# Writing the top-k selection on ScalarE, as Relu(x + 1) in two halves, in place of VectorE's comparison

## Chip, cores and metric

The kernel runs on one core of a Trainium2 chip. The metric is the device time of one execution in microseconds (us). Before the change the median of three runs is 3046.05 us (3039.1 to 3046.14). The profiled execution took 3044.01 us; its span, from the first instruction to the last, is 3041.8 us.

## What is computed

Four sequences of 2048 tokens of width 256 go through a layer norm, an attention with 16 heads of 16, and a small feed-forward part; both results are added to the input. For every token only 64 of the first 1920 tokens take part in the attention (those with the highest index score) and, beside them, the last 128 tokens (the window).

```
idx_scores = relu(einsum('bse,bae->bsa', q_idx, k_idx))   # 1920 per token
_, top_idx = top_k(idx_scores, 64)
scores_assoc = einsum('bhsd,bhskd->bhsk', q, k[top_idx]) * scale
weights = softmax(concatenate([scores_assoc, scores_work]))
out = weights[..., :64] @ v[top_idx] + weights[..., 64:] @ v_work
```

The kernel gathers nothing: it scores all keys and adds a very large negative number to the scores of the keys that are left out, so that their exponential is zero.

## The kernel before

The 8192 tokens are worked off in 16 chunks of 512, a chunk in 4 tiles of 128. **Phase one** (the first matmul of phase two starts at 456.1 us) computes norms, projections and the feed-forward part, one block `k` per chunk, with eight numbered slots in a block in which selection work for the first tiles is done beside. **Phase two** is the attention. A chunk has 64 steps: four quads of heads by 16 tiles of keys. Sixteen steps are called a window here (`WINDOW_STEPS`), and one tile of tokens of a later chunk is selected per window.

In one step of phase two the engines do this, each in its own order:

- TensorE writes the exclusion (L1217, `exclude_diag` times the mask) and the scores of four heads (L1309) into two of three rotating PSUM buffers ("turns"), then multiplies the previous step's probabilities with the values (`weigh_values`, L1260), and then does the step's job, if it has one: a window job (L271), a norm, a turn, a projection. The jobs share one PSUM bank, `misc`: each waits until the one before it has been read by VectorE. In steps 11 and 15 of a window it also fills a "pair" of index scores (L1204), which takes a turn of its own.
- ScalarE writes two exponentials of 1024 columns (L1096); once per quad it saves `outs` (L1069), and in steps 11 and 15 it reads out the pair with Relu (`drain_pair`, L1078), whose first part waits until the buffer's older tile has been selected.
- VectorE first reads the step's job (`drain_window`, L286, and others) and then does one operation of the selection (`topk_op`). Sixteen of these make a tile's selection: eight times `max` (L345) and `match_replace` (L347, writes -1 over the eight found). They run eight steps ahead (`TOPK_AHEAD`), so a tile's last one stands in step 7 of a window, and behind it, in the same step, the seventeenth, L353: `left_out` becomes 1 where the score is at least 0, and 0 where it is -1.
- SyncE waits for `left_out` and turns it into the mask tile with a transposing DMA (`turn_mask`, L335). There is one `left_out`, so the next tile's L353 waits for that DMA. A chunk's masks are read from the first step of the next chunk.

Tiles 0 to 3 are selected in phase one; L353 has a slot of its own there, the seventeenth of each tile. The order of all engines is written out by the program; nothing is planned at run time.

Of the kernel before, what the change touches and what calls it, by code (L numbers as in the profile page):

```python
# [7 lines left out]
TOPK, WINDOW, INDEX_DIM = 64, 128, 64  # L8
FFN_M, FFN_INNER = 64, 16
EPS = 1e-5  # L10
P = 128

TOKENS = BATCH * SEQ
CHUNK = 512
CHUNKS = TOKENS // CHUNK
TILES = CHUNK // P
CC = DIM // P
ASSOC = SEQ - WINDOW
# [23 lines left out]
WINDOW_STEPS = STEPS // TILES  # L42
# [54 lines left out]

INDEX_LEAD, TOPK_LEAD, TOPK_AHEAD, MASK_LEAD = 6, 4, 8, 4
INDEX_PIECES = 4
PIECE = ASSOC // INDEX_PIECES  # L100
PRO_JOBS = INDEX_LEAD * INDEX_PIECES + TILES * QUADS + 1

# [19 lines left out]
def pair_at(chunk, s):  # L122

    t, r = divmod(s, WINDOW_STEPS)
    if r in PAIR_STEPS and TILES * chunk + t + INDEX_LEAD < TOKENS // P:
        return t, PAIR_STEPS.index(r)
    return None
# [20 lines left out]
def early_slots():  # L148
# [3 lines left out]
    for g, first in enumerate((17, 27)):  # L152
        for i in range(INDEX_PIECES):
            at[first + i] = ("index", g, i)
# [10 lines left out]
FIRST_SLOT, FIRST_OP = 2, 21  # L165
OPS = 2 * (TOPK // 8) + 1
# [5 lines left out]
def pro_job(kind, g, i=0):  # L172

    return EARLY_ORDER.index((kind, g, i))
# [10 lines left out]
class Shared:  # L185
# [137 lines left out]
    def drain_index(self, act, count, tile, p, i):  # L323

        act.wait_ge(self.misc_filled, count + 1)
        if i == 0 and tile >= 2:
            act.wait_ge(self.topk_done, tile - 1)
        self.nc.scalar.activation(self.index_scores[p][:, i * PIECE:(i + 1) * PIECE], self.misc[:, 0:PIECE], mybir.ActivationFunctionType.Relu)\
            .then_inc(self.misc_drained, 1)

    def turn_mask(self, sp, tile, masks_u):

        sp.wait_ge(self.topk_done, tile + 1)
        at = tile % TILES * P
        sp.dma_start(masks_u[:, :, at:at + P], self.left_out[:, :], transpose=True).then_inc(self.masks_turned, 16)  # L335

    def topk_op(self, dve, tile, p, r, scored_by=None):

        if r < 2 * (TOPK // 8):
            if r == 0:  # L340
                dve.wait_ge(*scored_by)
            else:
                dve.wait_ge(self.topk_step, 2 * (TOPK // 8) * tile + r)
            if r % 2 == 0:
                self.nc.vector.max(self.top8[:, :], self.index_scores[p][:, :]).then_inc(self.topk_step, 1)  # L345
            else:
                self.nc.vector.match_replace(self.index_scores[p][:, :], self.top8[:, :], self.index_scores[p][:, :], -1.0)\  # L347
                    .then_inc(self.topk_step, 1)
        else:
            dve.wait_ge(self.topk_step, 2 * (TOPK // 8) * (tile + 1))  # L350
            if tile > 0:
                dve.wait_ge(self.masks_turned, 16 * tile)
            self.nc.vector.tensor_scalar(self.left_out[:, :], self.index_scores[p][:, :], 0.0, None, mybir.AluOpType.is_ge)\  # L353
                .then_inc(self.topk_done, 1)

# [27 lines left out]
def phase_one(nc, select, x_rows, wq, bq, wk, bk, wv, bv, wo, bo, wqi, bqi, wki, bki, Win, bin_, W1, b1, W2, b2,  # L385
# [18 lines left out]
    with ExitStack() as ctx:  # L404
# [68 lines left out]

        TURNS = (7, 9, 11, 14)

        def slot(k, point):

# [127 lines left out]
        def _(act):  # L607
# [22 lines left out]
            def beside(k, point):  # L630

                if slot(k, point) in EARLY_SLOTS:
                    kind, g, i = EARLY_SLOTS[slot(k, point)]
                    if kind == "index":
                        select.drain_index(act, pro_job(kind, g, i), g, g % 2, i)

            def block_of(k, m, u):
                for c in range(CC):
# [45 lines left out]
        def _(dve):  # L684
# [72 lines left out]
            def beside(k, point):  # L757

                if 0 <= slot(k, point) - FIRST_OP < TOPK_LEAD * OPS + TOPK_AHEAD:
                    g, r = divmod(slot(k, point) - FIRST_OP, OPS)  # L760
                    select.topk_op(dve, g, g % 2, r, (select.misc_drained, pro_job("index", g, 3) + 1))

            def block_of(k, m, u):
                drain_early(k, 0)
# [166 lines left out]
def phase_two(nc, select, q_parts, k_parts, values, index_qk, residual, out_rows,  # L931
# [8 lines left out]
    with ExitStack() as ctx:  # L940
# [120 lines left out]
        @block.scalar  # L1061
        def _(act):
            def save_outs(n, q):
                act.wait_ge(probs_used, quad_used(n, q))

                if n > 0:
                    last_use = job_position(n, "norm", q) if q < QUADS - CC else job_position(n, "proj", 1)
                    act.wait_ge(misc_filled, jobs_before(n) + last_use + 1)
                nc.scalar.activation(heads_out[:, q], outs[:, :], ACT.Copy).then_inc(outs_saved, 1)  # L1069

            def drain_pair(n, t, i):

                turn, p = pair_turn(n, t, i), t % 2
                act.wait_ge(scored, turn + 1)
                if i == 0:
                    act.wait_ge(select.topk_done, TILES * n + t + INDEX_LEAD - 1)
                buf = turn_buf(turn)
                nc.scalar.activation(  # L1078
                    select.index_scores[p][:, :].rearrange("p (a c) -> p a c", a=2)[:, :, i * PIECE:(i + 1) * PIECE],
                    scores[:, buf * 2 * CHUNK:(buf + 1) * 2 * CHUNK].rearrange("p (a c) -> p a c", a=2)[:, :, 0:PIECE],  # L1080
                    ACT.Relu).then_inc(exps_done, 1)

            act.wait_ge(tables_ready, 1)
            act.sem_inc(exps_done, SCORE_BUFS)
            act.sem_inc(outs_saved, SAVED)
            for m in range(CHUNKS // 2):
                for u in range(2):
                    n = 2 * m + u
                    for s in range(STEPS):
                        for h in range(2):  # L1090
                            turn = turns_before(n, s) + h
                            act.wait_ge(scored, turn + 1)
                            if h == 0:
                                act.wait_ge(probs_used, STEPS * n + s + 1)
                            buf = turn_buf(turn)
                            nc.scalar.activation(probs[s % 2][:, 2 * h:2 * h + 2],  # L1096
                                                 scores[:, buf * 2 * CHUNK:(buf + 1) * 2 * CHUNK]
                                                 .rearrange("p (a s) -> p a s", a=2), ACT.Exp).then_inc(exps_done, 1)
                        if s % KEY_TILES == 0 and s > 0:
                            save_outs(n, s // KEY_TILES - 1)  # L1100
                        if pair_at(n, s):
                            drain_pair(n, *pair_at(n, s))
                    save_outs(n, QUADS - 1)

        @block.vector
        def _(dve):
# [28 lines left out]
            for m in range(CHUNKS // 2):  # L1135
                for u in range(2):
                    n = 2 * m + u
# [12 lines left out]
                    for s in range(STEPS):  # L1150
                        if s in JOBS[n]:
                            pos, kind, arg = JOBS[n][s]
                            count = jobs_before(n) + pos
                            if kind == "norm":
                                drain_norm(count, QUADS * (n - 1) + arg, arg)
                            elif kind == "turn":
                                drain_turn(count, arg)
                            elif kind == "proj":
                                drain_proj(count, n, arg)
                            elif kind == "window":  # L1160
                                select.drain_window(dve, count, *arg)
                            elif kind == "shift":

                                dve.wait_ge(shift_loaded[u], 16 * SHIFT_LOADS * (m + 1))
                                dve.wait_ge(misc_filled, count + 1)
                                select.split_shift(dve, split_step, 2 * (n + 1), misc_drained, count, shift_split)
                        t, r = divmod(s + TOPK_AHEAD, WINDOW_STEPS)
                        tile, p = TILES * n + t + TOPK_LEAD, (t + TOPK_LEAD) % 2
                        if tile >= TOKENS // P:
                            continue  # L1170
                        if t >= 2:
                            scored_by = exps_done, SCORE_BUFS + pair_turn(n, t - 2, 1) + 1
                        elif n > 0:
                            scored_by = exps_done, SCORE_BUFS + pair_turn(n - 1, t + 2, 1) + 1
                        else:
                            scored_by = misc_drained, pro_job("index", INDEX_LEAD - 1, 3) + 1
                        select.topk_op(dve, tile, p, r, scored_by)
                        if r == WINDOW_STEPS - 1:

                            select.topk_op(dve, tile, p, r + 1)  # L1180
            last = jobs_before(CHUNKS)
            for q in range(QUADS):
                drain_norm(last + q, QUADS * (CHUNKS - 1) + q, q)
# [185 lines left out]
```

## Time and profile before

| | |
|---|---|
| median of three runs | 3046.05 us |
| the profiled execution | 3044.01 us, span 3041.8 us |
| TensorE busy | 2924.4 us (96%) |
| VectorE busy | 2695.1 us (89%) |
| ScalarE busy | 2348.6 us (77%) |
| L353, the comparison | 64 times, 74.2 us in all |
| L1096, the exponentials | 2048 times, 1980.5 us in all |
| mean granted TensorE clock | 0.994 |

A busy time is a mean over both phases. A TensorE that counts as busy can still be waiting: the ends of its matmuls are modelled. The lists of waits and the timelines, engine by engine, say more than the shares: in them the idle time before an instruction is given together with what ended it.

### The profile page before, as it was taken

What the parts mean: (1) busy time and instruction counts of PE and PEld (TensorE: products, weight loads), DVE (VectorE), ACT (ScalarE), POOL (GpSimd) and SP (SyncE); (2) the same over time, 40 slices, a digit from 0 to 9 for tenths busy, and PEclk for the clock granted to TensorE, in tenths of its full rate; (3) what the DMA queues carried; (4) which work ended last, traced back from release to release, by engine and by line L of the source; (5) the groups of instructions that cost most, each with busy time, mean ns of one, the idle gap of its engine ahead of it and who ended that gap; (6) DMA issues with size and microseconds to landing.
All of it is one profiled execution on the core that took longest, in us unless ns stands there. A gap on an engine that the chain in (4) does not pass through costs nothing.

```text
span 3041.8 us, 102307 instructions
## 1 busy us (share of the span) xinstructions
PE 2924.4 (96%) x47064; PEld 1080.2 (36%) x47064; DVE 2695.1 (89%) x2541; ACT 2348.6 (77%) x2607; POOL 323.9 (11%) x453
## 2 busy tenths in 40 slices
PE   6888988999999999999999999999999999999998
PEld 3444442333333333333333333333333333333332
DVE  4499967999999999999999999999999999999600
ACT  3545557888888888888888878888888888888886
POOL 3323333000000121000000220000002210000000
PEclk9999999999999999999999999999999999999999
DMA  3657446120212352211113440212123512021100
GB/s 111 159 144 179 138 150 89 16 52 17 52 29 47 73 89 39 42 24 38 38 36 63 73 84 18 45 18 52 29 56 66 90 38 46 18 42 26 23 16 9
DMA packets 284947, 180.38 MB, mean 59 GB/s; under 512 B 179315, under 2 KB 274326, under 8 KB 284502
## 3 DMA queue, kind: packets, MB, share of 16 engines
q1 hardware_dynamic: 268246, 139.97, 21.8%
q0 software_dynamic: 14368, 33.38, 5.8%
q8 instruction: 380, 6.23, 0.9%
q14 instruction: 65, 0.53, 0.1%
q10 hardware_dynamic: 1888, 0.28, 0.1%
HBM read 86.26 MB, written 55.05 MB: 46 GB/s over the span
## 4 chain that ended last, share of the span: by engine, by line
DVE 50%; PE 33%; issue 2%; ACT 0%; DVEq 0%; ACTq 0%
DVE index_scores L347 22%; DVE top L345 21%; PE scores L1309 12%; PE outs L1260 11%; PE scores L1217 4%; DVE maxima L286 4%; PE misc L1240 2%; DVE left_out L353 1%; PE scores L1204 1%; PE misc L1225 1%; PE misc L1231 1%; PE misc L271 0%; DVE normed L1113 0%; ACT probs L1096 0%; DVE shift_rest L295 0%
## 5 line engine op out<-in xcount | busy, mean ns | idle before, releaser
L1096 ACT ACTIVATE probs<-scores 128x1024 f32<-128x1024 f32 x2048 | 1980.5, 1024 | 404.2 <-PE scores L1309 402.4
L345 DVE MAX8 top<-index_scores 128x8 f32<-128x1920 f32 x512 | 1104.5, 2157 | 11.0 <-issue 0.7
L347 DVE MATCH_REPLACE8 index_scores<-top,index_scores 128x1920 f32<-128x1920 f32 x512 | 1097.0, 2143 | 0.0
L1309 PE MATMUL scores<-queries,keys 99*32 99x512 bf16 x16384 | 1074.0, 382 | 0.0
L1260 PE MATMUL outs<-probs,v_sb 128*17 128x512 f32 x8192 | 1063.1, 593 | 6.3 <-issue 4.7
L1309 PEld LDWEIGHTS scores<-queries,keys 99*32 99x32 bf16 x16384 | 350.5, 96 | 476.8 <-issue 252.6
L1217 PE MATMUL scores<-masks,exclude_diag 32*32 32x512 bf16 x15360 | 422.0, 386 | 9.8 <-issue 9.8
L1217 PEld LDWEIGHTS scores<-masks,exclude_diag 32*32 32x32 bf16 x15360 | 133.9, 88 | 557.7 <-ACT probs L1096 446.7
L1260 PEld LDWEIGHTS outs<-probs,v_sb 128*17 128x17 f32 x8192 | 216.3, 98 | 249.6 <-ACT probs L1096 31.9
L286 DVE TENSOR_REDUCE maxima<-misc 128x4 f32<-128x512 f32 x256 | 173.4, 677 | 34.7 <-PE misc L271 32.9
L271 PEld LDWEIGHTS misc<-window_keys,queries 96*32 96x32 bf16 (+1 forms) x3904 | 79.9, 95 | 199.1 <-issue 131.8
L1078 ACT ACTIVATE index_scores<-scores 128x960 f32<-128x960 f32 x116 | 112.6, 970 | 39.9 <-PE scores L1204 39.9
L1111 DVE RECIPROCAL inverse<-misc 128x16 f32<-128x16 f32 x64 | 15.7, 245 | 131.8 <-PE misc L1225 131.8
L271 PE MATMUL misc<-window_keys,queries 96*32 96x128 bf16 (+1 forms) x3904 | 102.3, 219 | 28.7 <-DVE maxima L286 23.2
L1204 PE MATMUL scores<-index_k,index_q 64*128 64x480 f32 x464 | 124.8, 615 | 0.0
L232 POOL DMA_DIRECT2D index_k<-index_qk x8 | 4.2, 527 | 1073.8 <-PE scores L1204 1065.7
L878 PE MATMUL bank<-xnT,wT 128*128 128x512 f32 x256 | 118.2, 605 | 0.0
L256 POOL DMA_DIRECT2D v_sb<-values x182 | 96.2, 537 | 140.2 <-DMA v_sb<-values 85.6
L248 POOL DMA_DIRECT2D keys<-k_parts x84 | 44.3, 529 | 534.0 <-DMA keys<-k_parts 275.8
L662 ACT ACTIVATE keys<-sT,b_c,w_c 128x512 f32<-128x512 f32 x128 | 97.4, 819 | 0.0
L353 DVE TENSOR_SCALAR left_out<-index_scores 128x1920 bf16<-128x1920 f32 x64 | 74.2, 1159 | 2.1
L600 POOL TENSOR_TENSOR parts<-keys,parts 128x512 bf16<-128x512 f32 x64 | 74.1, 1158 | 5.1
(104 smaller groups left out, 1329.1 us busy)
## 6 DMA issues: line engine op xcount, KB each, us to landing
queries<-q_parts SPq DMA_DIRECT2D x96, 256.0 KB, 4.2
keys<-k_parts POOLq DMA_DIRECT2D x84, 256.0 KB, 4.7
q_parts<-parts SPq DMA_DIRECT2D x32, 384.0 KB, 3.3
k_parts<-parts SPq DMA_DIRECT2D x32, 384.0 KB, 2.8
keys<-in_L_attn_x_dram SPq DMA_DIRECT2D x18, 512.0 KB, 3.9
values<-v_out SPq DMA_DIRECT2D x16, 544.0 KB, 5.1
residual<-res SPq DMA_DIRECT2D x16, 512.0 KB, 3.2
y<-residual SPq DMA_DIRECT2D x16, 512.0 KB, 4.6
```

Of the source, the lines that this page charges most:

```text
L271: mm = self.nc.tensor.matmul(self.misc[c:c + width, j * WINDOW:(j + 1) * WINDOW], queries[0:STACK, 4 * q + j, t * P + c:t * P + c + width] ...
L286: self.nc.vector.reduce_max(self.maxima[:, t, 4 * q:4 * q + 4], self.misc[:, :].rearrange("p (h w) -> p h w", h=4), mybir.AxisListType.X). ...
L345: self.nc.vector.max(self.top8[:, :], self.index_scores[p][:, :]).then_inc(self.topk_step, 1)
L347: self.nc.vector.match_replace(self.index_scores[p][:, :], self.top8[:, :], self.index_scores[p][:, :], -1.0)\
L353: self.nc.vector.tensor_scalar(self.left_out[:, :], self.index_scores[p][:, :], 0.0, None, mybir.AluOpType.is_ge)\
L878: mm = nc.tensor.matmul(out_bank(f"{name}{o}")[:, :], wT[:, i, c, o * P:(o + 1) * P], xnT[:, c], start=c == 0, stop=c == CC - 1)
L1078: nc.scalar.activation(select.index_scores[p][:, :].rearrange("p (a c) -> p a c", a=2)[:, :, i * PIECE:(i + 1) * PIECE], scores[:, buf * 2 ...
L1096: nc.scalar.activation(probs[s % 2][:, 2 * h:2 * h + 2], scores[:, buf * 2 * CHUNK:(buf + 1) * 2 * CHUNK] .rearrange("p (a s) -> p a s", a ...
L1204: mm = nc.tensor.matmul(score_bank(turn, half)[:, 0:PIECE], select.index_q[p][rows, :], select.index_k[rows, i * PIECE:(i + 1) * PIECE], s ...
L1217: nc.tensor.matmul(score_bank(turns_before(n, s) + j // 2, j % 2)[to, :], exclude_diag[at, at], masks[u][at, tile, :], start=True, stop=False)
L1260: mm = nc.tensor.matmul(outs[32 * j:32 * j + V_COLS, :], v_sb[:, q, j, kt * V_COLS:(kt + 1) * V_COLS], probs[s % 2][:, j], start=kt == 0, ...
L1309: mm = nc.tensor.matmul(score_bank(turn, j)[c * BLOCK:(c + 1) * BLOCK, :], keys[0:ROWS, head, at:at + BLOCK], queries[u][0:ROWS, head, :], ...
```

## The change

The comparison leaves VectorE. A new `keep_rest` on ScalarE writes `left_out` as Relu(score + 1), in two parts of 960 columns. What was found (-1) becomes 0; the others, whose score is at least 0, become 1 or more. The exclusion multiplies this with -1e30, and the exponential of the sum is zero either way.

In phase two the parts stand behind the exponentials of steps 9 and 10 of a window (`KEEP_STEPS`); the comparison stood in step 7. The first part waits for the tile's last selection operation and for the DMA that turned the tile before. In phase one both parts stand together in one slot per tile, seven slots behind the one in which the comparison stood, VectorE's slot stays empty, and SyncE turns the masks in blocks 8, 10, 12 and 14 in place of 7, 9, 11 and 14. The waits on `topk_done` count two per tile. VectorE's first operation of a tile now also waits for its own last one of the tile before.

```
+KEEP_STEPS = (9, 10)
+KEEPS = len(KEEP_STEPS)
...
     def topk_op(self, dve, tile, p, r, scored_by=None):
...
-            dve.wait_ge(self.topk_step, 2 * (TOPK // 8) * (tile + 1))
-            if tile > 0:
-                dve.wait_ge(self.masks_turned, 16 * tile)
-            self.nc.vector.tensor_scalar(self.left_out[:, :], self.index_scores[p][:, :], 0.0, None, mybir.AluOpType.is_ge)\
-                .then_inc(self.topk_done, 1)
...
+    def keep_rest(self, act, tile, part):
+
+        if part == 0:
+            act.wait_ge(self.topk_step, 2 * (TOPK // 8) * (tile + 1))
+            if tile > 0:
+                act.wait_ge(self.masks_turned, 16 * tile)
+        cols = slice(part * (ASSOC // KEEPS), (part + 1) * (ASSOC // KEEPS))
+        self.nc.scalar.activation(self.left_out[:, cols], self.index_scores[tile % 2][:, cols],
+                                  mybir.ActivationFunctionType.Relu, bias=1.0).then_inc(self.topk_done, 1)
...
-        TURNS = (7, 9, 11, 14)
+        TURNS = (8, 10, 12, 14)
+
+        KEEP_SLOTS = [FIRST_OP + OPS * (g + 1) + 6 for g in range(MASK_LEAD)]
...
+                if slot(k, point) in KEEP_SLOTS:
+                    for part in range(KEEPS):
+                        select.keep_rest(act, KEEP_SLOTS.index(slot(k, point)), part)
...
+                        t, r = divmod(s, WINDOW_STEPS)
+                        if r in KEEP_STEPS and TILES * n + t + MASK_LEAD < TOKENS // P:
+                            select.keep_rest(act, TILES * n + t + MASK_LEAD, KEEP_STEPS.index(r))
...
-                        if r == WINDOW_STEPS - 1:
-
-                            select.topk_op(dve, tile, p, r + 1)
```

## Rows read from the trace of the kernel before

**Rows 1.** The page: its span, and each engine's busy time, share and instructions.

```profile
span 3041.8 us, 102307 instructions
PE 2924.4 (96%) x47064; PEld 1080.2 (36%) x47064; DVE 2695.1 (89%) x2541; ACT 2348.6 (77%) x2607; POOL 323.9 (11%) x453
```

**Rows 2.** ScalarE's timeline, chunk 15: start, us, what, count, idle time before.

```profile
2936.82 1.94 ACT L1096 ACTIVATE probs<-scores 128x1024 f32<-128x1024 f32 x2 [0.26 <-PE scores L1309]
2939.03 1.94 ACT L1096 ACTIVATE probs<-scores 128x1024 f32<-128x1024 f32 x2 [0.27 <-PE scores L1309]
```

**Rows 3.** TensorE's timeline of the same step.

```profile
2937.99 0.43 PE L1217 MATMUL scores<-masks,exclude_diag 32*32 32x512 bf16 x16
2938.36 1.05 PE L1309 MATMUL scores<-queries,keys 99*32 99x512 bf16 x16
2939.23 1.03 PE L1260 MATMUL outs<-probs,v_sb 128*17 128x512 f32 x8
```

**Rows 4.** ScalarE's timeline, chunk 6, steps 9 to 12 of the second window.

```profile
1493.47 1.94 ACT L1096 ACTIVATE probs<-scores 128x1024 f32<-128x1024 f32 x2 [0.49 <-PE scores L1309]
1495.67 1.94 ACT L1096 ACTIVATE probs<-scores 128x1024 f32<-128x1024 f32 x2 [0.26 <-PE scores L1309]
1498.10 1.94 ACT L1096 ACTIVATE probs<-scores 128x1024 f32<-128x1024 f32 x2 [0.49 <-PE scores L1309]
1500.39 0.97 ACT L1078 ACTIVATE index_scores<-scores 128x960 f32<-128x960 f32 x1 [0.35 <-PE scores L1204]
1501.31 1.02 ACT L1096 ACTIVATE probs<-scores 128x1024 f32<-128x1024 f32 x1
```

**Rows 5.** ScalarE's timeline: behind steps 1, 33 and 40 of chunk 6.

```profile
1434.12 1.94 ACT L1096 ACTIVATE probs<-scores 128x1024 f32<-128x1024 f32 x2 [1.29 <-PE scores L1309]
...
1516.45 1.94 ACT L1096 ACTIVATE probs<-scores 128x1024 f32<-128x1024 f32 x2 [1.14 <-PE scores L1309]
...
1533.84 1.94 ACT L1096 ACTIVATE probs<-scores 128x1024 f32<-128x1024 f32 x2 [1.56 <-PE scores L1309]
```

**Rows 6.** ScalarE's timeline: behind step 1 of chunk 15.

```profile
2878.47 1.94 ACT L1096 ACTIVATE probs<-scores 128x1024 f32<-128x1024 f32 x2 [0.85 <-PE scores L1309]
```

**Rows 7.** TensorE's timeline in step 40 of chunk 6.

```profile
1532.47 0.41 PE L271 MATMUL misc<-window_keys,queries 96*32 96x128 bf16 x16 [0.89 <-DVE maxima L286]
```

**Rows 8.** Waits of TensorE's weight loads: us in total, times, longest.

```profile
PEld misc L271 <- DVE maxima L286: 65.7, 62, 2.1
```

**Rows 9.** VectorE's timeline, chunk 6, beside rows 4.

```profile
1494.06 1.16 DVE L353 TENSOR_SCALAR left_out<-index_scores 128x1920 bf16<-128x1920 f32 x1
1495.14 0.68 DVE L286 TENSOR_REDUCE maxima<-misc 128x4 f32<-128x512 f32 x1
```

**Rows 10.** ScalarE's timeline, chunk 6, step 0 of the fourth window.

```profile
1551.32 1.94 ACT L1096 ACTIVATE probs<-scores 128x1024 f32<-128x1024 f32 x2
1553.14 0.60 ACT L1069 ACTIVATE heads_out<-outs 128x512 f32<-128x512 f32 x1
1553.62 1.96 ACT L1096 ACTIVATE probs<-scores 128x1024 f32<-128x1024 f32 x2
```

**Rows 11.** Groups of instructions: busy us, mean ns of one, idle before.

```profile
L662 ACT ACTIVATE keys<-sT,b_c,w_c 128x512 f32<-128x512 f32 x128 | 97.4, 819 | 0.0
...
L656 ACT ACTIVATE squares<-bank,bq_c 128x512 bf16<-128x512 f32 x32 | 21.9, 684 | 0.0
...
L353 DVE TENSOR_SCALAR left_out<-index_scores 128x1920 bf16<-128x1920 f32 x64 | 74.2, 1159 | 2.1
```

**Rows 12.** ScalarE's timeline, chunk 6, step 9 of the fourth window.

```profile
1571.54 1.94 ACT L1096 ACTIVATE probs<-scores 128x1024 f32<-128x1024 f32 x2 [0.27 <-PE scores L1309]
```

**Rows 13.** VectorE's timeline beside it.

```profile
1573.73 1.16 DVE L353 TENSOR_SCALAR left_out<-index_scores 128x1920 bf16<-128x1920 f32 x1
```

**Rows 14.** The mask tiles' 64 transposing DMAs, from issue to landing.

```profile
DMA to landing us min/median/max: 4.1/4.5/8.2
```

**Rows 15.** Phase one: stretch; busy PE, PEld, DVE, ACT, POOL; clock, DMA share, GB/s.

```profile
200.00:400.00 200.00, 179.07 (x620) 89.40 (x618) 195.28 (x277) 113.00 (x186) 75.04 (x72) 0.99 0.63 161
```

More of the change, by code:

```diff
@@ L326, in drain_index @@
         if i == 0 and tile >= 2:
-            act.wait_ge(self.topk_done, tile - 1)
+            act.wait_ge(self.topk_done, KEEPS * (tile - 1))
         self.nc.scalar.activation(self.index_scores[p][:, i * PIECE:(i + 1) * PIECE], self.misc[:, 0:PIECE], mybir.ActivationFunctionType.Relu)\
@@ L331, in turn_mask @@
     def turn_mask(self, sp, tile, masks_u):
-        sp.wait_ge(self.topk_done, tile + 1)
+        sp.wait_ge(self.topk_done, KEEPS * (tile + 1))
         at = tile % TILES * P
@@ L337, in topk_op @@
     def topk_op(self, dve, tile, p, r, scored_by=None):
[L339 to L348, printed above, removed]
-        else:
-            dve.wait_ge(self.topk_step, 2 * (TOPK // 8) * (tile + 1))
+        if r == 0:
+            dve.wait_ge(*scored_by)
+        if tile > 0 or r > 0:
+            dve.wait_ge(self.topk_step, 2 * (TOPK // 8) * tile + r)
+        if r % 2 == 0:
+            self.nc.vector.max(self.top8[:, :], self.index_scores[p][:, :]).then_inc(self.topk_step, 1)
+        else:
+            self.nc.vector.match_replace(self.index_scores[p][:, :], self.top8[:, :], self.index_scores[p][:, :], -1.0)\
+                .then_inc(self.topk_step, 1)
+    def keep_rest(self, act, tile, part):
+        if part == 0:
+            act.wait_ge(self.topk_step, 2 * (TOPK // 8) * (tile + 1))
             if tile > 0:
-                dve.wait_ge(self.masks_turned, 16 * tile)
-            self.nc.vector.tensor_scalar(self.left_out[:, :], self.index_scores[p][:, :], 0.0, None, mybir.AluOpType.is_ge)\
-                .then_inc(self.topk_done, 1)
+                act.wait_ge(self.masks_turned, 16 * tile)
+        cols = slice(part * (ASSOC // KEEPS), (part + 1) * (ASSOC // KEEPS))
+        self.nc.scalar.activation(self.left_out[:, cols], self.index_scores[tile % 2][:, cols],
+                                  mybir.ActivationFunctionType.Relu, bias=1.0).then_inc(self.topk_done, 1)
 def build(nc, x, wq, bq, wk, bk, wv, bv, wo, bo, wqi, bqi, wki, bki, Win, bin_, W1, b1, W2, b2, Wout, bout, out):
@@ L760, in beside @@
                     g, r = divmod(slot(k, point) - FIRST_OP, OPS)
-                    select.topk_op(dve, g, g % 2, r, (select.misc_drained, pro_job("index", g, 3) + 1))
+                    if r < OPS - 1:
+                        select.topk_op(dve, g, g % 2, r, (select.misc_drained, pro_job("index", g, 3) + 1))
             def block_of(k, m, u):
@@ L1075, in drain_pair @@
                 if i == 0:
-                    act.wait_ge(select.topk_done, TILES * n + t + INDEX_LEAD - 1)
+                    act.wait_ge(select.topk_done, KEEPS * (TILES * n + t + INDEX_LEAD - 1))
                 buf = turn_buf(turn)
```

## The prediction

> **What bounds the kernel now.** I read the page first [rows 1]: TensorE 96% busy, VectorE 89%, ScalarE 77%. That makes VectorE look like the bound besides TensorE, and taking 64 operations off it look like a gain. Shares don't decide this, so next I read the timelines of single steps, in which the start-to-start time of the first exponential of a step gives the step's length.
>
> The last chunk has no selection, so it shows the loop of TensorE and ScalarE alone. A step there is 2939.03 - 2936.82 = 2.21 us (most are 2.20) and ScalarE idles 0.27 us in it [rows 2]. TensorE's exclusion starts at 2937.99, which is 0.15 us behind the end of the first exponential (2936.82 + 1.02) whose buffer it needs; the scores follow, and the next step's exponential starts 1.04 us behind the exclusion. 1.02 + 0.15 + 1.04 = 2.21: the plain step is a closed loop, exponential, exclusion, scores, exponential. TensorE itself could do it in some 2.11 us: 0.37 for the exclusion, 0.87 for the scores (from the starts) [rows 3], and two rounds of 0.43 for the values. So neither engine has much to give: 0.1 us on TensorE, and on ScalarE 2.20 less two exponentials at 1.82 from first start to the next instruction [rows 10], 0.38 us.
>
> With selection, chunks 1 to 13 each take 160.7 to 161.7 us, and I laid their 64 steps side by side. Step by step they repeat within 0.01 us nearly everywhere: 2.20 for a plain step, 2.43 with a window job, 2.79 with a norm or turn, 3.21 with a pair [rows 4]. All of these are the loop or TensorE's own work. Only three steps are longer than their like, and there ScalarE's idle time says by how much: step 1, 1.29 against 0.85 in the last chunk, 0.44 us; step 33, 1.14 against the 0.49 of a step with a window job, 0.65; step 40, 1.56 against 0.49, 1.07 [rows 4 to 6]. TensorE stands before a job then, until VectorE has read the one before from the shared bank [rows 7, 8]. Hence VectorE's total cost to the path is 2.16 us of a chunk, however full it is. It is only just a bound: what can be won by relieving it ends there.
>
> **What the change removes.** A comparison lasts 1159 ns [rows 11], and the next instruction starts 1.08 us behind it [rows 9]. Four of them are 4.32 us less of VectorE in a chunk, more than the 2.16. By place: before step 33 one comparison is gone (1.08 against 0.65); before step 40 TensorE would arrive 0.65 earlier and VectorE 1.08 earlier, which alone leaves 0.64 us of the stall, but the later steps 25 and 26 (below) hold TensorE back by 0.9, so it is gone too. Step 1 has three comparisons fewer before it. Over the kernel: step 33 in 15 chunks 9.8 us, step 40 in 15 chunks 16.1, step 1 in the 11 chunks where it is so 4.8 (in three others a stop of TensorE in step 0 that names no engine covers it). Saved in phase two: 30.7 us; after that, VectorE is late nowhere.
>
> In phase one VectorE is busy 195.28 of 200 us [rows 15], the nearest thing to a bound, though TensorE has 179. Four times 1.08 is at most 4.3 us, at least nothing; I take 3. ScalarE has 113 of 200 there, and its two parts per tile lie in that idle time: nothing. If that cover were gone they would cost 8 us. Two parts in one slot stand eight slots behind the selection's last operation, so nothing waits.
>
> **What it adds.** The price of a part. Nearest rows: the pair's Relu reads 960 columns in 0.97 us from PSUM without a pointer for the bias [rows 4]. A bias pointer adds 0.08 (684 ns for 512 columns [rows 11] against 0.60 [rows 10]). From SBUF, with bias and scale pointers, 512 columns take 819 ns [rows 11], 0.055 more than 684 + 80. In a queue an instruction overlaps the next by 0.12 (0.60 becomes 1553.62 - 1553.14 = 0.48 [rows 10]). Lowest: 0.97 - 0.12 = 0.85. Highest, with all of the 819's excess: 0.97 + 0.22 - 0.12 = 1.07. I take 0.96, nearest to the Relu with one pointer.
>
> A step with a part therefore needs 1.82 + 0.96 = 2.78 us of ScalarE. That ScalarE's work really sets a step once it is over 2.20 is seen where it saves `outs`: 1.82 + 0.48 = 2.30 us from 1551.32 to 1553.62, with no idle time [rows 10]. And a loop that is closed doesn't give it back in the next plain step: ScalarE's exponential is then late, and so is the exclusion that waits for it.
>
> By steps of a chunk: step 9 of the first window is 2.79 already (a turn job), nothing; its step 10, 2.20, +0.58. Second and third window: step 9 +0.58, step 10 with a window job 2.43, +0.35 [rows 4]. Fourth: twice +0.58. Sum 5 x 0.58 + 2 x 0.35 = 3.60. A little comes back: the pair step is TensorE's (3.21), TensorE is ahead of ScalarE by now, and the loop through both exponentials there needs 0.91 + 1.02 + 0.15 + 1.04 = 3.12, so 0.09 in each of four windows. Left 3.24 us, in the 15 chunks that select: 48.6 us.
>
> **The page's rules.** The Trainium skill, "ScalarE: Activation LUTs", section "Rules for kernel authors", says to do a relu on VectorE rather than on ScalarE; here the rows say the same of this operation alone (1.16 us on VectorE against two parts of some 1.07 each on ScalarE), though the engine that is nearer to the bound would argue the other way. The skill's "VectorE: DVE Perf Modes", section on the TRN2 errata of SBUF sources, gives ScalarE a fixed extra latency when it reads SBUF, 350 cycles measured where 149 were specified; at 1.2 GHz that is, as an estimate, 0.17 us, where the rows leave 0.055. By it a part would take 1.07 and the sum would be some 12 us higher.
>
> **Other edits.** The masks: a part ends about 1.1 us behind step 10's second exponential, some 2 us later than the comparison did, and the DMA lands at most 8.2 us later [rows 14]; the masks now land at least 5.7 us before the next chunk's first exclusion, so some 3.5 are left: nothing. SyncE's queue behind that wait holds only work of the next window. The new wait on the last operation stands ahead of what is behind it in ScalarE's queue, the next exponentials: the case is a rival below. ScalarE's pair in step 11 waits for its own two parts, long done. In phase one the last mask is turned in block 14 as before.
>
> **The sum.** 48.6 - 30.7 - 3 = +14.9 us on the profiled execution's 3044.0 (a span of 3041.8 and 2.2 around it), 3058.9. The median of the runs is 2 us higher, which is within their spread. I say 3059. With the part at 0.85: 7 steps x 0.11 x 15 = 11.6 less, 3047; at 1.07: 11.6 more, and some 1.2 for the first window's step 9, 3072. With the 4.3 or 0 of phase one the case's own range is 3046 to 3075. Below 0.3% (9 us) a difference can't be told from none.
>
> **Rivals.** (a) *The loop takes the parts in*, faster. ScalarE idles 0.27 to 0.49 us in each step; if TensorE, which has two buffers ready, let it catch up within a window, 16 x 0.3 us would cover 2 x 0.6, and only the gain is left: 3044.0 - 30.7 - 3 = 3010. For it: ScalarE 77% busy. Against it: the loop's sum of 2.21 and the 2.30 of [rows 10]. It decides from the point where TensorE has work that doesn't need the late exponential. 0.14.
> (b) *The two cancel*: parts near 0.85, or half of each excess taken in by steps with jobs: 3044.0 + 24 - 34 = 3034 to 3053. 0.22.
> (c) *The wait replaces the stall*, much slower: ScalarE stands at the first part until VectorE's last operation is done. In the fourth window this one ends at 1573.7 [rows 13] and ScalarE would come at 1571.54 + 1.82 = 1573.36 [rows 12], 0.3 us before. Against it: VectorE is 2 us earlier by then. If VectorE stays as late as now and waits of 0.3 to 1 us arise in half the windows, 30 times 0.65, or the stalls at 33 and 40 stay: 3059 + 20 = 3079 or more. 0.09.
> (d) The change not doing what it says would be table loads for Relu between exponentials; the pair's Relu stands there without one [rows 4], so I leave it out.
>
> The forecast has the remaining 0.55. Slower by over 0.3%: 0.50 of it, all of (c), nothing of (a), 0.01 of (b): 0.60. Within: 0.05 + 0.16 = 0.21. Faster: (a) and some of (b), 0.19. For the range I go down into (b) and part of the way to (a), and up to (c): 3028 to 3080.
>
> **What would show it.** Steps 25, 41, 57 and 58 at 2.78 with no idle time of ScalarE in them; steps 26 and 42 at 2.78, not 2.43; steps 33 and 40 at 2.43; step 1 at 2.79; no idle of ScalarE that names the last match-replace; TensorE's wait for `maxima` near nothing; a chunk of 161.8 us in place of 160.7. Wrong it is if the step behind a part is shorter than 2.20 (a), if a part isn't within 0.85 to 1.07 in pitch, or if ScalarE waits for VectorE (c).

## The result: 0.2% slower, less than half of what was forecast

The changed kernel takes 3047.43 us in the median of 20 runs (3043.04 to 3056.82), the kernel before 3041.53 us in its 20 (3038.64 to 3046.14). The ratio is 1.0021, 95% interval 1.0015 to 1.0027: slower by some 6 us. Forecast were 14.9 us. The time lies in the range given, and the sign is right, but the size is not. By the bound of 9 us that the prediction itself named, it belongs to the class "within 0.3%", to which I had given 0.21. The forecast of 3059 was added up from the profiled execution's 3044.0, which is 2.5 us above the median of the 20 runs; so it was also measured from a place that is a little too high.

The page of the changed kernel, its span, its busy times, and the head of the chain that ended last:

```profile
span 3051.0 us, 102434 instructions
PE 2954.1 (97%) x47064; PEld 1091.4 (36%) x47064; DVE 2630.9 (86%) x2477; ACT 2448.2 (80%) x2735; POOL 322.9 (11%) x453
...
PE 71%; ACT 8%; issue 3%; DVE 3%; DVEq 0%; ACTq 0%
```

and the same head for the kernel before:

```profile
DVE 50%; PE 33%; issue 2%; ACT 0%; DVEq 0%; ACTq 0%
```

Against [rows 1] VectorE has 64 us less to do and ScalarE 100 us more. The chain has turned over: before, half of it ran through VectorE, now 3%, and 8% run through ScalarE, 5% in the exponentials and 3% in the new parts. That half of the chain lay on VectorE did not mean that half of the time could be won there. The groups of the changed kernel (busy us, mean ns, idle before):

```profile
L1090 ACT ACTIVATE index_scores<-scores 128x960 f32<-128x960 f32 x116 | 114.8, 990 | 20.1 <-PE scores L1216 20.1
L359 ACT ACTIVATE left_out<-index_scores 128x960 bf16<-128x960 f32 x128 | 129.0, 1012 | 0.3 <-DVE index_scores L349 0.3
```

A part lasts 1.01 us; ScalarE waited 0.3 us in all for VectorE in front of parts. The timeline of ScalarE over steps 25 to 28 of chunk 6 is the stretch that answers to [rows 4]:

```profile
1501.18 1.94 ACT L1108 ACTIVATE probs<-scores 128x1024 f32<-128x1024 f32 x2 [0.49 <-PE scores L1321]
1503.01 1.00 ACT L359 ACTIVATE left_out<-index_scores 128x960 bf16<-128x960 f32 x1
1503.90 1.94 ACT L1108 ACTIVATE probs<-scores 128x1024 f32<-128x1024 f32 x2
1505.71 1.02 ACT L359 ACTIVATE left_out<-index_scores 128x960 bf16<-128x960 f32 x1
1506.60 1.96 ACT L1108 ACTIVATE probs<-scores 128x1024 f32<-128x1024 f32 x2
1508.41 1.01 ACT L1090 ACTIVATE index_scores<-scores 128x960 f32<-128x960 f32 x1
1509.62 1.94 ACT L1108 ACTIVATE probs<-scores 128x1024 f32<-128x1024 f32 x2 [0.20 <-PE scores L1321]
```

Steps 25 and 26 are 2.72 and 2.70 us with no idle time of ScalarE (before: 2.20 and 2.43), and the pair step 27 is 3.02 (before: 3.21). In chunk 14 the third and fourth window have no pairs, so that there a plain step stands behind the parts, and it is shorter than 2.20: 2.11 us in step 43, whose first exponential starts the last of these rows (the next step's starts at 2837.31), and 2.08 in step 59.

```profile
2834.31 1.03 ACT L359 ACTIVATE left_out<-index_scores 128x960 bf16<-128x960 f32 x1
2835.20 4.04 ACT L1108 ACTIVATE probs<-scores 128x1024 f32<-128x1024 f32 x4
```

Steps 33 and 40 end like this:

```profile
1524.12 1.03 ACT L1108 ACTIVATE probs<-scores 128x1024 f32<-128x1024 f32 x1 [0.49 <-PE scores L1321]
...
1540.44 1.03 ACT L1108 ACTIVATE probs<-scores 128x1024 f32<-128x1024 f32 x1 [0.49 <-PE scores L1321]
```

0.49 in place of 1.14 and 1.56 [rows 5]: both stalls are gone. TensorE's weight loads still wait for `maxima` in phase two, 18.8 us in 30 waits of at most 0.7 (before: 61.9 in 60), but steps 33 and 40 are as long as any other with a window job, so these waits no longer lengthen a step. The whole balance of a chunk, by the start-to-start times of its steps (medians over chunks 1 to 13; but for step 1 in a few chunks they repeat within 0.02 us), is:

| step | before | after | |
|---|---|---|---|
| 1 | 3.23 | 2.79 | -0.44 |
| 33, 40 | 3.08, 3.50 | 2.43, 2.43 | -1.72 |
| 10; 25, 41, 57; 58 | 2.20 | 2.72 (58: 2.70) | +2.58 |
| 26, 42 | 2.43 | 2.70 | +0.54 |
| 11, 27, 43, 59 | 3.21 | 3.00, then 3.02 | -0.78 |
| sum | 160.73 | 160.91 | +0.18 |

In the two profiled executions the span grew by 9.2 us: 5.7 until the first exponential of phase two (457.9 to 463.6 us), 5.1 in the first 15 chunks, and -1.5 in the rest. Chunks 1 to 13 differ by the steps' 0.16 to 0.19 each, except three with a stop of TensorE that names no engine (0.5 to 0.8) and chunk 6 (0.3); chunk 0 has 0.6 and chunk 14, without the pairs of its third and fourth window, 0.7. Whether the 5.7 belongs to the change was the first question for the chip.

### The profile page after: what moved, and what is told of

The parts are those of the page before. It is cut to its first block, busy times and chain, and to the rows that moved or that the text cites. A ratio compares the mean times of both kernels' runs of the same rounds, so it can differ in the third digit from the quotient of the medians.

```text
span 3051.0 us, 102434 instructions
## 1 busy us (share of the span) xinstructions
PE 2954.1 (97%) x47064; PEld 1091.4 (36%) x47064; DVE 2630.9 (86%) x2477; ACT 2448.2 (80%) x2735; POOL 322.9 (11%) x453
## 4 chain that ended last, share of the span: by engine, by line
PE 71%; ACT 8%; issue 3%; DVE 3%; DVEq 0%; ACTq 0%
PE scores L1321 28%; PE outs L1272 25%; PE scores L1229 10%; ACT probs L1108 5%; ACT left_out L359 3%; PE scores L1216 2%; PE misc L1252 2%; PE misc L274 1%; PE misc L1237 1%; DVE index_scores L349 1%; DVE top L347 1%; PE misc L1243 1%; DVE maxima L289 0%; PE misc L282 0%; DVE normed L1128 0%
## 5 line engine op out<-in xcount | busy, mean ns | idle before, releaser
L1229 PE MATMUL scores<-masks,exclude_diag 32*32 32x512 bf16 x15360 | 454.4, 385 | 13.2 <-issue 10.3
L1229 PEld LDWEIGHTS scores<-masks,exclude_diag 32*32 32x32 bf16 x15360 | 142.5, 88 | 584.7 <-ACT probs L1108 456.4
L359 ACT ACTIVATE left_out<-index_scores 128x960 bf16<-128x960 f32 x128 | 129.0, 1012 | 0.3 <-DVE index_scores L349 0.3
L1143 DVE TENSOR_TENSOR y<-misc,y 128x512 f32<-128x512 f32 x32 | 22.1, 691 | 68.2 <-PE misc L1252 68.2
```

The lines of the kernel that those rows point to most:

```text
L359: self.nc.scalar.activation(self.left_out[:, cols], self.index_scores[tile % 2][:, cols], mybir.ActivationFunctionType.Relu, bias=1.0).the ...
L1229: nc.tensor.matmul(score_bank(turns_before(n, s) + j // 2, j % 2)[to, :], exclude_diag[at, at], masks[u][at, tile, :], start=True, stop=False)
```

## The experiments

The theory behind them (A): every step has a price by itself, and a chunk is the sum. A part costs what two exponentials and the part take over the step as it was; a comparison taken off VectorE pays only where VectorE keeps TensorE waiting. The rivals are named with each run. In all ratios the kernel before ran on the same chip.

**Phase one set back.**

```
-        TURNS = (8, 10, 12, 14)
-        KEEP_SLOTS = [FIRST_OP + OPS * (g + 1) + 6 for g in range(MASK_LEAD)]
+        TURNS = (7, 9, 11, 14)
+        KEEP_SLOTS = []
...
+                    else:
+                        select.compare(dve, g, g % 2)
```

`compare` is the old comparison on VectorE, counting two on `topk_done`.

> Phase one as before the change (VectorE's comparison in its slot, masks turned in blocks 7, 9, 11, 14), phase two as changed. Theory A (the two ScalarE parts in one slot are not hidden in phase one; the profile of the changed kernel starts phase two 5.7 us later): phase two starts at about 458 us again and the time falls 2 to 6 us below the changed kernel's 3047.4, to about 3043. Rival B (the later start was the scatter of one execution): start within 2 us of the changed kernel's 463.6, time 3047. Steps of phase two in both: 2.72 us where a part stands, 3.02 for the pair step behind them, 160.9 us a chunk.

Measured: 3049.23 us, ratio 1.0019 (1.0008 to 1.0029). Its phase two (its first exponential) starts at 459.4 us, a chunk takes 160.9. Theory A's forecast of a time lower by 2 to 6 us isn't borne out: the ratio is the changed kernel's, 1.0021, though the width of the interval would leave room for 2 or 3 us. The start of phase two moves by as much from one profile to another: 452.8 to 459.4 us among the programs of this study that have phase one as before, 456.1 to 463.6 among those that have it as changed. Each was profiled once, so what of it belongs to the program and what to the single execution is not shown.

**Phase two set back.** The parts stay in phase one, and VectorE compares in phase two:

```
-                        if r in KEEP_STEPS and TILES * n + t + MASK_LEAD < TOKENS // P:
+                        if r in KEEP_STEPS and t in KEEP_WINDOWS and TILES * n + t + MASK_LEAD < TOKENS // P:
...
+                        if r == WINDOW_STEPS - 1 and t % TILES not in KEEP_WINDOWS:
+                            select.compare(dve, tile, p)
```

with `KEEP_WINDOWS = ()`.

> Phase one as changed (two ScalarE parts in one slot), phase two as before (VectorE's comparison in step 7). Theory A: phase one loses 2 to 6 us, 3044 to 3047 against 3041.5 before. Rival B: 3041.5. The step of my prediction (phase one gains 3 us): 3038.5. Steps of phase two as before: 160.7 us a chunk with the stalls in steps 1, 33 and 40.

Measured: 3044.8 us, ratio 1.0008 (0.9999 to 1.0017), phase two starts at 456.4 us. A detail that I had not foreseen: the stalls are a little longer here than before (3.34, 3.14 and 3.51 us in steps 1, 33 and 40), 0.18 us a chunk. VectorE's comparisons last the same but start later behind the tile's last selection operation: 2.18 us behind its start before (this first row and 1494.06 in [rows 9]), 2.23 here (2.24 in most chunks):

```profile
1491.88 2.14 DVE L347 MATCH_REPLACE8 index_scores<-top,index_scores 128x1920 f32<-128x1920 f32 x1
...
1492.30 2.14 DVE L350 MATCH_REPLACE8 index_scores<-top,index_scores 128x1920 f32<-128x1920 f32 x1
1494.53 1.16 DVE L358 TENSOR_SCALAR left_out<-index_scores 128x1920 bf16<-128x1920 f32 x1
```

That is what step 33 loses; why the comparison starts later is open. It holds for every run below in which VectorE still compares in phase two. In 15 chunks the 0.18 are 2.7 us, as much as this run loses in all; so the phase one of the change costs nothing that can be told from none and brings nothing that can be told from none, within some 3 us either way. The two runs together leave the loss in phase two.

**One window only.** The parts in the second window, VectorE's comparison everywhere else: phase one set back as above, and

```
+KEEP_WINDOWS = (1,)
```

> ScalarE writes the selection only in the second window of a chunk (steps 25 and 26); in the other three, and in phase one, VectorE compares as before. Theory A (a part costs 0.52 in a plain step and 0.27 beside a window job, the pair step gives 0.19 back, and VectorE's stalls in steps 33 and 40, 1.72 us together, need only one comparison less and TensorE's 0.6 us delay): a chunk is 160.7 + 0.60 - 1.68 = 159.6 us, the time 3041.5 - 16 = 3025. Step 1 keeps its 0.44. Rival C (each comparison moved costs what it brings, about +0.05 us a window as in the changed kernel): 3042.

Measured: 3022.84 us, ratio 0.9934 (0.9922 to 0.9947). ScalarE's timeline behind steps 25, 26 and 27, and behind step 40:

```profile
1484.93 1.94 ACT L1119 ACTIVATE probs<-scores 128x1024 f32<-128x1024 f32 x2
1486.74 1.02 ACT L368 ACTIVATE left_out<-index_scores 128x960 bf16<-128x960 f32 x1
1487.63 1.96 ACT L1119 ACTIVATE probs<-scores 128x1024 f32<-128x1024 f32 x2
1489.44 1.01 ACT L1101 ACTIVATE index_scores<-scores 128x960 f32<-128x960 f32 x1
1490.65 1.03 ACT L1119 ACTIVATE probs<-scores 128x1024 f32<-128x1024 f32 x1 [0.20 <-PE scores L1334]
...
1521.47 1.02 ACT L1119 ACTIVATE probs<-scores 128x1024 f32<-128x1024 f32 x1 [0.49 <-PE scores L1334]
```

A chunk is 159.65 us where 159.6 was expected; both long stalls are gone with one comparison less, and the price is paid in one window. Rival C is out. This kernel beats both, the one before by 0.66%. Of the 20 us, 15 are in the chunks by the two profiles and 5 in an earlier start of phase two, which the change doesn't explain; so 0.5% is what the steps show. The stall of step 1 is still there.

**Next to no comparison in phase two.** To price VectorE's share alone, the kernel leaves out the writing of the selection: VectorE compares 8 of the 1920 columns, and ScalarE has no parts.

```
+                            select.compare(dve, tile, p, slice(0, 8))
```

> Before's kernel with the comparison of phase two cut to 8 of 1920 columns on VectorE and no part on ScalarE (the masks of all later tiles are stale: left out is the writing of the selection). It prices what VectorE's comparison costs the path. Theory A: the stalls of steps 1, 33 and 40 go and nothing is added, 158.6 us a chunk, 3041.5 - 30.7 = 3011. Rival D (VectorE still stalls TensorE somewhere, or another wait takes its place): above 3020.

Measured: 3020.99 us, ratio 0.9932 (0.9919 to 0.9944). A chunk is 159.36 us, not 158.6. TensorE and ScalarE in step 40:

```profile
1522.16 0.41 PE L275 MATMUL misc<-window_keys,queries 96*32 96x128 bf16 x16 [0.60 <-DVE maxima L290]
```

```profile
1523.53 1.03 ACT L1119 ACTIVATE probs<-scores 128x1024 f32<-128x1024 f32 x1 [1.27 <-PE scores L1334]
```

The stalls of steps 1 and 33 are gone, in step 40 0.79 us are left. Rival D is right in this: VectorE still comes too late there, once TensorE is not held back by anything else. The prediction had reckoned that 0.64 us would be left without a delay of TensorE, and here that delay is missing. A part of the 0.79 is the comparison of 8 columns itself, which isn't free. VectorE here, then in the changed kernel, in both from a tile's last selection operation to the next window job:

```profile
1482.51 2.14 DVE L350 MATCH_REPLACE8 index_scores<-top,index_scores 128x1920 f32<-128x1920 f32 x1
1484.74 0.17 DVE L358 TENSOR_SCALAR left_out<-index_scores 128x8 bf16<-128x8 f32 x1
1484.82 0.68 DVE L290 TENSOR_REDUCE maxima<-misc 128x4 f32<-128x512 f32 x1
...
1499.59 2.14 DVE L349 MATCH_REPLACE8 index_scores<-top,index_scores 128x1920 f32<-128x1920 f32 x1
1501.65 0.68 DVE L289 TENSOR_REDUCE maxima<-misc 128x4 f32<-128x512 f32 x1
```

From start to start that is 2.31 us here and 2.06 with no comparison; before the change it was 3.26 (1491.88 to 1495.14). So this run saves 0.95 us ahead of both stalls, and the prediction's sum by place gives 1.07 + 0.65 - 0.95 = 0.77 for step 40, where 0.79 is measured. With no comparison at all, which no run shows, the estimate by the same rows is 1.72 - 1.20 = 0.52 us. It also tells why one window does nearly as well as this (159.65 us a chunk against 159.36): the 0.60 us that the parts cost in that window take the place of a stall that would be there anyhow. That kernel's chunk is the longer one by 0.29 us, since its stall of step 1 remains.

**The last window only** (`KEEP_WINDOWS = (3,)`).

> ScalarE writes the selection only in the fourth window of a chunk (steps 57 and 58); VectorE compares in the other three and in phase one. Theory A (it depends on the place): 0.52 + 0.50 - 0.19 = 0.83 us added, only the 0.44 of step 1 saved, the stalls of steps 33 and 40 stay: 161.1 us a chunk, 6 us slower than before, 3048. Rival C (any one comparison taken off VectorE brings the same 20 us as in the second window): 3023.

Measured: 3059.6 us, ratio 1.0064 (1.0050 to 1.0078). A chunk is 161.6 us, 0.5 more than theory A gave, and chunk 14 takes 5.4 us more than before (its steps 57 and 59 are 5.17 and 4.11 us long). ScalarE's timeline in steps 57 and 58 of chunk 6, then of chunk 14, and VectorE's beside the latter:

```profile
1574.57 1.94 ACT L1119 ACTIVATE probs<-scores 128x1024 f32<-128x1024 f32 x2 [0.27 <-PE scores L1334]
1576.82 1.00 ACT L368 ACTIVATE left_out<-index_scores 128x960 bf16<-128x960 f32 x1 [0.31 <-DVE index_scores L350]
1577.73 1.92 ACT L1119 ACTIVATE probs<-scores 128x1024 f32<-128x1024 f32 x2
...
2867.72 1.94 ACT L1119 ACTIVATE probs<-scores 128x1024 f32<-128x1024 f32 x2 [0.26 <-PE scores L1334]
2871.98 1.00 ACT L368 ACTIVATE left_out<-index_scores 128x960 bf16<-128x960 f32 x1 [2.32 <-DVE index_scores L350]
2872.89 1.92 ACT L1119 ACTIVATE probs<-scores 128x1024 f32<-128x1024 f32 x2
```

```profile
2869.80 2.14 DVE L350 MATCH_REPLACE8 index_scores<-top,index_scores 128x1920 f32<-128x1920 f32 x1
```

The last selection operation ends at 2871.94, and the part starts at 2871.98, with the exponentials of the next step behind it. This is the prediction's rival (c) at work: with the first comparisons of the chunk still on VectorE, that engine is as late as before when ScalarE comes to step 57, and the step becomes 3.16 us rather than 2.72. In the changed kernel, where the comparisons before are gone, it happens once in the whole run, in chunk 14, with 0.28 us. By the two profiles the chunks take 20.3 us more in all, and the ratio says 19.

**The first window only** (`KEEP_WINDOWS = (0,)`).

> ScalarE writes the selection only in the first window of a chunk (steps 9 and 10), VectorE in the others and in phase one. Theory A: VectorE waits for TensorE at the projections of steps 12 and 14 anyway, so the comparison before them costs nothing and all three stalls stay; 0.52 - 0.21 = 0.31 us are added: 161.0 us a chunk, 5 us slower than before, about 3046. Rival C (a comparison less brings 20 us wherever it stood): 3022.

Measured: 3051.92 us, ratio 1.0035 (1.0021 to 1.0048), a chunk 161.21 us. ScalarE behind step 33:

```profile
1518.99 1.03 ACT L1119 ACTIVATE probs<-scores 128x1024 f32<-128x1024 f32 x1 [1.20 <-PE scores L1334]
```

The stall is as long as ever (1.20, before 1.14): a comparison that stands ahead of steps 12 and 14, where VectorE waits for TensorE's projections, costs nothing and brings nothing when it goes. The steps are as expected but for 0.17 us, the longer stalls of the run with phase two set back. The time is 5.9 us above the 3046 expected; those 0.17 are 2.6 us of it in 15 chunks, and the rest is open.

**Two windows** (`KEEP_WINDOWS = (1, 2)`).

> ScalarE in the second and third window, VectorE in the first and fourth and in phase one. Theory A, by adding: the one window's 159.65 us, and 0.52 + 0.27 - 0.19 = 0.60 for the third window, less the 0.44 of step 1: 159.8 us a chunk, 2 to 3 us slower than the one window alone, 3025. Rival F (the steps' prices don't add up, ScalarE waits for VectorE in step 41 as it did in step 57 in the fourth window alone): over 160.2 us a chunk, 3031 or more.

Measured: 3032.68 us, ratio 0.9971 (0.9960 to 0.9982). A chunk is 159.76 us, where 159.8 was the sum, and ScalarE doesn't wait for VectorE, so rival F's mechanism is out by the trace. The time is nevertheless the one that F gave, 3031 or more, and not theory A's 3025: the whole is 10 us above the one window, where the steps account for some 2. The rest lies outside the repeating steps (in the profiles 5.2 us in the start of phase two, and some 2 in the first steps of chunk 7), and its cause is open.

**The pair one step later.** Jobs where they were, `PAIR_STEPS = (12, 15)`: behind the parts now stands a plain step.

> The changed kernel with the first pair of index scores in step 12 in place of 11, jobs where they were, so that a plain step (27, 43, 59) stands behind the two parts. Theory L (my prediction: exponential, exclusion, scores is a closed loop of 2.20 us): these steps are 2.20 and nothing comes back in them. Theory T (TensorE's own 2.20 us sets a plain step, and the loop through the exponential is shorter, about 2.08, because half of the exclusion is done ahead of it): TensorE, held back by ScalarE in step 10, is ahead and the steps are 2.08 to 2.12, a chunk some 0.3 us shorter, 4 us in all.

Measured: 3056.42 us, ratio 1.0053 (1.0036 to 1.0070). ScalarE and TensorE over steps 26 and 27:

```profile
1502.02 1.02 ACT L359 ACTIVATE left_out<-index_scores 128x960 bf16<-128x960 f32 x1
1502.91 4.04 ACT L1108 ACTIVATE probs<-scores 128x1024 f32<-128x1024 f32 x4
1507.30 0.97 ACT L1090 ACTIVATE index_scores<-scores 128x960 f32<-128x960 f32 x1 [0.35 <-PE scores L1216]
```

```profile
1503.46 0.95 PE L1229 MATMUL scores<-masks,exclude_diag 32*32 32x512 bf16 x16
1504.34 1.05 PE L1321 MATMUL scores<-queries,keys 99*32 99x512 bf16 x16
```

Four exponentials follow each other in 4.04 us, that is a step of 2.10, in the first window 2.08. Theory T holds, theory L, the prediction's, falls. The exclusion shows how: its 16 matmuls are spread over 0.95 us here where a plain step has 0.43 [rows 3]. The half whose buffer is free runs ahead, the other half waits for the late exponential, and the scores start 0.88 us behind the first half. The part of the theory that forecast the time (4 us less) misses: the pair step, no longer behind the parts, is 3.21 again, and in step 12 of the first window it adds itself to a projection (5.07 us for 3.93). A chunk is 161.4 us.

**The bias.** The part as `Relu` with no bias; the kernel then doesn't leave out scores of exactly 0.

> The changed kernel's part without the bias of 1 (Relu(x); scores of exactly 0 are then not left out). Price of the bias: if it is read through a pointer, as the projections' is (0.08 us), a part falls from 1.01 to 0.93 us and the steps with parts from 2.72 to 2.64; if the constant costs nothing, both stay.

A single execution took 3048.99 us; a part lasts 1012 ns, exactly as with the bias, and the steps are 2.72 and 2.70. The constant costs nothing, and the 0.04 us by which a part is longer than the pair's 0.97 [rows 4] is not the bias's. In like places, behind an idle time of ScalarE, a part takes 1.00 (1576.82 in the run with the last window only) and a pair 0.97, so some 0.03 can be the source's, SBUF in place of PSUM. But the recorded length changes with the place as well: a pair that follows a part at once takes 1.01 (1508.41 above).

**Six small parts.** `KEEP_STEPS = (9, 10, 11, 12, 13, 14)`, `PAIR_STEPS = (14, 15)`, phase one set back; some window jobs move with the pairs.

> Six parts of 320 columns behind steps 9 to 14 in place of two of 960, both pairs in steps 14 and 15, window jobs also in step 11, phase one as before the change. Estimate of a part from 0.60 us for 512 and 1.01 for 960 columns: about 0.44 us, 0.32 to 0.38 in a queue, so exponentials and part take 2.14 to 2.20 us, no more than a plain step. Theory A: no step is lengthened, VectorE's stall of step 40 keeps some 0.8 us as without any comparison, a chunk is 159.4 us, 3020. Rival E (every insertion between exponentials delays TensorE whatever its size): steps of 2.4 and more, above 3040.

Measured: 3062.7 us, ratio 1.0084 (1.0069 to 1.0099). ScalarE at steps 57 and 58 of chunk 6, and TensorE at the chunk's end:

```profile
1581.46 0.47 ACT L367 ACTIVATE left_out<-index_scores 128x320 bf16<-128x320 f32 x1
1581.84 1.94 ACT L1118 ACTIVATE probs<-scores 128x1024 f32<-128x1024 f32 x2
1583.66 0.47 ACT L367 ACTIVATE left_out<-index_scores 128x320 bf16<-128x320 f32 x1
1584.04 1.94 ACT L1118 ACTIVATE probs<-scores 128x1024 f32<-128x1024 f32 x2
```

```profile
1598.37 0.44 PE L1239 MATMUL scores<-masks,exclude_diag 32*32 32x512 bf16 x16 [1.43 <-DMA masks<-left_out]
```

Two verdicts. The small parts are free in a plain step: steps 57 to 61, each with one, are 2.20 us, so rival E's mechanism is out, and what a part costs is its excess over the step, not its being there. But the run is the slowest of all, 3062.7 us where theory A gave 3020. Pair and part in step 14 of a window cost 1.44 us of a step that was 1.82 (3.26), where the pair alone cost 1.01 in step 11; and the selection is done so late (step 62) that the masks' DMA makes the next chunk wait, 15 times, 18.7 us in all. A cover that I had called nothing, the masks' time to land, is real when it is gone.

## Why the prediction went wrong, step by step

- **VectorE's cost to the path, 2.16 us a chunk.** Right for the changed kernel (steps 1, 33 and 40 at 2.79, 2.43, 2.43), and so was the argument by place. What is left of the stall of step 40 without TensorE's delay was put at 0.64 us; 0.79 is measured with a comparison of 8 columns still there, and 0.52 is the estimate with none. A comparison's absence is worth 1.20 us ahead of a job, not 1.08.
- **The price of a part, 0.96 us.** The failed term. From the start of a part to the next exponential it is 0.89 (1503.01 to 1503.90). I had added 0.08 for a bias pointer; the run without a bias shows that this constant costs nothing. With it gone the rows give 0.97 + 0.055 - 0.12 = 0.90 (of the 0.055 for the read from SBUF some 0.03 is seen). A step with a part is 2.72 and 2.70 us, not 2.78. In a chunk that is 3.12 for 3.60, and in 15 chunks 7.2 us of the sum. The number lay in the range given, in its lower part.
- **What the pair step gives back, 0.09 us.** The second failed term: 0.21 in the first window, 0.19 in each other, 0.78 a chunk for 0.36, in 15 chunks 6.3 us of the sum.
- **The closed loop.** The reasoning behind that term was wrong. I read the exclusion's 0.15 us behind the exponential as what sets a plain step. The loop is shorter, 2.08 to 2.10 us, as the pair one step later shows, since TensorE can do half of the exclusion ahead; 2.20 is TensorE's own. So a delay of ScalarE is given back, 0.1 us in a plain step and 0.2 in a pair step. A step behind a part shorter than 2.20 was the sign that I had named for rival (a), and it came: that rival is right in kind, but the loop takes in 0.1 to 0.2 us a window and not 0.3 a step. My own sum for TensorE, 2.11, lacked 0.1 us between the fp32 matmuls of the values and the exclusion.
- **Phase one, 3 us won.** Not borne out: with phase one alone changed the ratio is 1.0008 (0.9999 to 1.0017), which the longer stalls explain, and a gain of 3 us is at the very edge of what that leaves. A VectorE that is 98% busy was not proof that it sets the end there; what takes the 4.3 us back I did not show.
- **The wait (c).** Rightly left out for the changed kernel (0.3 us in all), and real in a kernel close to it, with the parts in the last window alone.
- **The page's rules.** The fixed extra latency of SBUF sources in the Trainium skill, "VectorE: DVE Perf Modes", section on the TRN2 errata, was taken by me from its measured 350 against 149 cycles, as an estimate of 0.17 us. The traces don't show that much. The same section's table, 224 and 172 cycles of fixed cost for ScalarE from SBUF and from PSUM, gives at 1.2 GHz an estimate of 0.043 us for the difference. Behind an idle time the traces come near that, 1.004 us from SBUF and 0.970 from PSUM for 960 columns each, 0.034 (medians in the run with the last window only); inside an unbroken queue they don't, 1.012 and 1.009 (means in the changed kernel; the 990 ns of the pair's group above mixes the two places).

Put together with the measured terms, phase two is (3.12 - 0.78) x 15 = 35.1 us of parts less the 30.7 us of stalls, +4.4 us (a little more, since chunk 14 lacks two pair steps); the two profiles show +5.1 in the 15 chunks, the medians +5.9 in all. The forecast's excess is the two terms, 7.2 and 6.3 us, less the 3 us of phase one. The working found the right steps and the right sign from a difference of two large sums, and in such a difference 0.06 us a part and 0.1 us a pair step are the whole result.

## What to carry to other kernels

Before work is moved off a nearly full engine, find the steps in which another engine stands still for it: only those can be won, and a single piece of work taken away just ahead of them can win nearly all (here one comparison of four: 0.66%, 0.5% of it in the steps), while the same move elsewhere costs (0.35% in the first window, 0.64% in the last). Price the receiving side step by step against what each step really needs, and split the moved work so that a piece fits into the idle time of one step; but keep an eye on what the later finish makes late. To learn if a loop or an engine sets a step, don't trust a waiting time that fits: delay the loop once and see how much the next step gives back.

## What was not expected of the hardware

- A constant bias of 1 in ScalarE's Relu costs nothing (1012 ns for 960 columns with and without), though a projection with a bias read per partition takes 0.08 us longer than the saving of `outs` without one [rows 10, 11].
- In an unbroken queue ScalarE's recorded lengths grow without its pace changing: the first part of the changed kernel takes 1.00 us and the second 1.02, and the next exponential starts 0.89 us behind the start of either (1503.01 to 1503.90, 1505.71 to 1506.60). The pace is to be read from the starts.
- Between TensorE's fp32 matmuls of the values and the next exclusion or pair there is 0.1 us that no wait explains; between them and a window job there is none (exclusion at 1502.35 and window job at 1504.45, 0.96 and 0.86 us behind the start of the values), so a window job of 0.33 us lengthens a plain step by only 0.23:

```profile
1501.39 1.03 PE L1272 MATMUL outs<-probs,v_sb 128*17 128x512 f32 x8
1502.35 0.43 PE L1229 MATMUL scores<-masks,exclude_diag 32*32 32x512 bf16 x16
1502.71 1.05 PE L1321 MATMUL scores<-queries,keys 99*32 99x512 bf16 x16
1503.59 1.03 PE L1272 MATMUL outs<-probs,v_sb 128*17 128x512 f32 x8
1504.45 0.40 PE L274 MATMUL misc<-window_keys,queries 96*32 96x128 bf16 x16
```

- Outside the steady steps the programs differ by several us, in the start of phase two and in stops of TensorE at the heads of a few chunks: two windows and one are 10 us apart where the steps account for 2. The runs of a single program spread as well (3043.04 to 3056.82 for the changed kernel). A change of a few us is better read from the steps than from the time.
